# The first two groups of a cross-attention and feed-forward kernel go through a loop of their own; the regrouping of queries goes through memory

**Profiler page.** One profiled execution on the slowest core, in us unless ns is written; L12 is line 12 of the kernel. 1 busy time (PEld: TensorE's weight loads), 2 busy tenths in 40 slices (PEclk: granted clock), 3 DMA queues, 4 the chain that ended last, 5 costly groups with the idle time before them and its releaser, 6 DMA issues.

```text
span 1365.3 us, 19504 instructions
## 1 busy us (share of the span) xinstructions
PE 1236.2 (91%) x6224; PEld 634.0 (46%) x6224; DVE 816.8 (60%) x1424; ACT 629.1 (46%) x1122; POOL 292.3 (21%) x403
## 2 busy tenths in 40 slices
PE   2475799999999999999999999999999999999998
PEld 1233354544545454544545454454545445454543
DVE  4354466666666666666656666665666666665532
ACT  2142545545454545545444554545455454545332
POOL 4031212213121321313122221312122131212100
PEclk9987899999999999999999999999999999999999
DMA  9804032332424232332414233242323324141000
GB/s 216 146 18 101 23 89 67 98 81 80 99 71 99 73 95 69 99 80 87 98 57 103 72 94 75 87 100 74 94 67 101 78 84 96 64 100 48 9 31 31
DMA packets 82117, 111.16 MB, mean 81 GB/s; under 512 B 19936, under 2 KB 31200, under 8 KB 82016
## 3 DMA queue, kind: packets, MB, share of 16 engines
q1 hardware_dynamic: 78752, 106.77, 29.2%
q0 software_dynamic: 3264, 3.15, 2.4%
HBM read 34.87 MB, written 16.78 MB: 38 GB/s over the span
## 4 chain that ended last, share of the span: by engine, by line
PE 54%; SPq 21%; issue 10%; DVE 8%; DMA 4%; ACT 1%; POOL 1%; DVEq 0%; POOLq 0%; ACTq 0%
PE bank L579 13%; SPq L159 12%; PE bank L555 9%; PE bank L563 8%; PE bank L528 6%; SPq L165 5%; PE bank L505 4%; PE bank L492 4%; PE bank L471 4%; PE bank L509 4%; DMA qT<-xT_lo 3%; SPq L173 3%; DVE negmax L697 2%; DVE act_raw L748 1%; DVE neg_rcp L713 1%
## 5 line engine op out<-in xcount | busy, mean ns | idle before, releaser
L697 DVE TENSOR_REDUCE negmax<-bank 128x4 f32<-128x512 f32 x256 | 175.5, 689 | 189.6 <-PE bank L471 188.3
L359 ACT ACTIVATE gate<-bank 128x512 bf16<-128x512 f32 x256 | 152.2, 595 | 289.0 <-PE bank L555 288.9
L563 PE MATMUL bank<-xqT,wg 128*128 128x512 bf16 x1024 | 263.0, 379 | 3.8 <-DVE act_raw L748 2.4
L555 PE MATMUL bank<-xqT,wg 128*128 128x512 bf16 x1024 | 264.1, 380 | 0.0
L579 PE MATMUL bank<-wl,act_raw 128*128 128x512 fp8e4 x1024 | 255.3, 386 | 0.0
L325 ACT ACTIVATE probs<-bank 128x512 f32<-128x512 f32 x256 | 144.0, 592 | 203.8 <-PE bank L492 128.4
L748 DVE TENSOR_TENSOR act_raw<-bank,gate 128x512 fp8e4<-128x512 f32 x256 | 174.8, 683 | 41.5 <-PE bank L563 34.1
L251 POOL TENSOR_TENSOR attn_lo<-attn,attn_hi 128x512 fp32r<-128x512 f32 x64 | 81.9, 1280 | 536.9 <-ACT attn_hi L339 536.9
L471 PE MATMUL bank<-kbd,xT_hi 128*128 128x512 f32 x256 | 143.5, 561 | 18.1 <-DVE negmax L697 16.6
L563 PEld LDWEIGHTS bank<-xqT,wg 128*128 128x128 fp8e4 x1024 | 98.1, 98 | 130.2 <-DVE act_raw L748 13.7
L579 PEld LDWEIGHTS bank<-wl,act_raw 128*128 128x128 fp8e4 x1024 | 90.7, 99 | 121.2 <-issue 33.1
(11 more groups left out here) (60 smaller groups left out, 1435.0 us busy)
## 6 DMA issues: line engine op xcount, KB each, us to landing
qT<-xT_hi SPq DMA_DIRECT2D x512, 64.0 KB, 2.0
x_t<-in_x SPq DMA_DIRECT2D x64, 256.0 KB, 2.8
qT<-xT_lo SPq DMA_DIRECT2D x256, 64.0 KB, 2.0
kbd<-kT SPq DMA_DIRECT2D x256, 64.0 KB, 2.0
out<-out_t SPq DMA_DIRECT2D x64, 256.0 KB, 2.1
ctx_t<-in_ctx SPq DMA_DIRECT2D x16, 256.0 KB, 3.0
wg<-in_L_ffn_w_gating POOLq DMA_DIRECT2D x8, 256.0 KB, 16.6
act_raw<-in_L_xattn_Wc SPq DMA_DIRECT2D x1, 1024.0 KB, 7.4
```

Of the source, the lines that this page charges most:

```text
L359: nc.scalar.activation(gate[t % 2][:], g_bank[t % 2][:], ACT.Gelu_apprx_tanh).then_inc(gelu_done, 1)
L555: mm = nc.tensor.matmul(g_bank[m % 2][:], wg8[:, 0, c, m * P:(m + 1) * P], xqT[q % 2][:, c, :], start=(c == 0), stop=(c == KC - 1))
L563: mm = nc.tensor.matmul(f_bank[m % 2][:], wg8[:, 1, c, m * P:(m + 1) * P], xqT[q % 2][:, c, :], start=(c == 0), stop=(c == KC - 1))
L697: nc.vector.tensor_reduce(negmax[s % 2][:].rearrange("p (j g) -> p g j", j=J)[:, g, :], b[:].rearrange("p (j t) -> p j t", j=J), AX.X, ALU ...
```

**Old kernel.**

- span of the profiled execution: 1365.3 us
- its own time: 1367.13 us
- median of 3 runs: 1364.46 us
- busy: TensorE / VectorE / ScalarE / GpSimd: 1236.2 / 816.8 / 629.1 / 292.3 us
- mean granted TensorE clock: 0.978
- chain of waits: TensorE / SyncE queue / "issue" / VectorE / transfers: 54 / 21 / 10 / 8 / 4%
- SyncE queue, one issue in the chain: 0.59 us, about 0.63 us apart
- VectorE, one of each, 262 to 343 us: maximum / low half / `xn` / low keys / quantize: 0.690 / 0.687 / 0.533 / 0.281 / 0.751 us
- first normalisation: stats + aggregate: 0.682 + 0.182 us
- residual add, second normalisation: add + stats + aggregate: 0.681 + 0.695 + 0.182 us
- divide / turned maxima: 0.689 + 0.692 + 0.691 / 0.276 us

**Computes.**

```python
q = layernorm(x)                       # (64, 128, 512)
qh = q.reshape(b, s, 4, 4, 32).transpose(0, 2, 3, 1, 4)
kh = vh = ctx.reshape(b, s, 4, 32).transpose(0, 2, 1, 3)
probs = softmax(einsum('bghsd,bgtd->bghst', qh, kh) / sqrt(32))
o = einsum('bghst,bgtd->bghsd', probs, vh).transpose(0, 3, 1, 2, 4).reshape(b, s, 512)
x = x + o @ Wc.T + bc
h = e4m3(layernorm(x))
a = gelu(h @ e4m3(w_gating[0])) * (h @ e4m3(w_gating[1]))   # 2048 wide
x = x + e4m3(a) @ e4m3(w_linear)
```

**Patch.** A loop of ten steps (`STEPS`) ahead of the periods takes the eight sequences of the first two groups one behind the other: in step j sequence j is transposed and regrouped, j-1 gets its maxima, j-2 its scores, j-3 its values, and the first four also their projection and second normalisation (j-4, j-5, j-6). The periods then run from 0. In the loop other PSUM banks are used (all four maxima of a sequence in bank 5, queries in bank 0, keys in bank 1). The loads of the weights, earlier issued together, are issued one per step by GpSimd, which also clears `kbd`; the sorted copy of `Wc` lies in `x_t[2]`, and the third group of x is loaded later. For every sequence, in the loop and in the periods, each half of the queries is stored to a tile in DRAM with one transfer and read back with two (high) or one (low), instead of eight and four transfers from SBUF to SBUF.

```diff
+    hi_scratch = nc.dram_tensor("hi_scratch", [R, P, D], F32, kind="Internal").ap()
+    lo_scratch = nc.dram_tensor("lo_scratch", [R, P, D], F32, kind="Internal").ap()
...
+        def q_bank_of(s):
+            return bank[0] if s < 2 * R else q_bank
+        def k_bank_of(s):
+            return bank[1] if s < 2 * R else k_bank
+        def xq_bank_of(s):
+            return (bank[1] if s < R else k_bank)[:].bitcast(BF16)
+        def maxT_bank(s):
+            return bank[0] if s < 2 * R else emax_bank[1] if s % R != 2 else emax_bank[0]
+        def w_bank(j):
+            return (bank[4], bank[6], bank[7], bank[4])[j]
...
+        FILL = 2 * R
+        STEPS = FILL + 2
+        PERIODS = range(NQ)
+        def filled(s):
+            return 0 <= s < FILL
+        def first_quad(s):
+            return 0 <= s < R
...
                 sp.wait_ge(qhi_done, s + 1)
                 if s >= R:
                     sp.wait_ge(sc_done, G * (s - R) + G)
-                for j in range(J):
-                    for r in (0, 2):
-                        sp.dma_start(qT[s % R][r * HD:(r + 1) * HD, j].rearrange("d g t -> d (g t)").bitcast(F32),
-                                     xT_hi[s % R][j * HD:(j + 1) * HD, :].bitcast(F32)).then_inc(qhi_in[s % R], 16)
+                sp.dma_start(hi_scratch[s % R], xT_hi[s % R][:].bitcast(F32)).then_inc(qhi_out[s % R], 16)
             def queries_lo(s):
                 sp.wait_ge(qlo_done, s + 1)
-                for j in range(J):
-                    sp.dma_start(qT[s % R][HD:2 * HD, j].rearrange("d g t -> d (g t)").bitcast(F32),
-                                 xT_lo[j * HD:(j + 1) * HD, :].bitcast(F32)).then_inc(qlo_in, 16)
+                if s >= R:
+                    sp.wait_ge(sc_done, G * (s - R) + G)
+                sp.dma_start(lo_scratch[s % R], xT_lo[:].bitcast(F32)).then_inc(qlo_out, 16)
+            def queries_hi_back(s):
+                sp.wait_ge(qhi_out[s % R], 16 * (s // R + 1))
+                for r in (0, 2):
+                    sp.dma_start(qT[s % R][r * HD:(r + 1) * HD].rearrange("d j g t -> d j (g t)").bitcast(F32),
+                                 hi_scratch[s % R].rearrange("(j d) c -> d j c", j=J)).then_inc(qhi_in[s % R], 16)
+            def queries_lo_back(s):
+                sp.wait_ge(qlo_out, 16 * (s + 1))
+                sp.dma_start(qT[s % R][HD:2 * HD].rearrange("d j g t -> d j (g t)").bitcast(F32),
+                             lo_scratch[s % R].rearrange("(j d) c -> d j c", j=J)).then_inc(qlo_in[s % R], 16)
             def keys_spread(s):
                 sp.wait_ge(kT_done, s + 1)
...
                 if s + XS * R < NB:
                     load_x(s + XS * R)
-            for k in range(R):
+            load_x(0)
+            load_ctx(0)
+            for k in range(1, R):
                 load_x(k)
-            load_ctx(0)
             sp.dma_start(wc_f32, Wc.rearrange("(r p) c -> p r c", p=P)).then_inc(wc_in, 16)
-            for k in range(R):
-                load_x(R + k)
-            load_ctx(1)
             sp.dma_start(bc_rows[:], bc.rearrange("(a n) -> a n", a=1).broadcast_to([P, D])).then_inc(bc_in, 16)
-            for k in range(R):
-                load_x(2 * R + k)
-            sp.wait_ge(c_dve, 5)
+            sp.wait_ge(c_dve, 3)
+            for j in range(STEPS):
+                if filled(j):
+                    queries_hi(j)
+                    queries_lo(j)
+                if j < R:
+                    load_x(R + j)
+                if j == 1:
+                    load_ctx(1)
+                if filled(j):
+                    queries_hi_back(j)
+                    queries_lo_back(j)
+                    if j == 0:
+                        sp.wait_ge(c_pool, 5)
+                    keys_spread(j)
+                if filled(j - 1):
+                    maxima(j - 1)
+                if R <= j < 2 * R:
+                    if j == R:
+                        sp.wait_ge(wc_turned, J)
+                    load_x(R + j)
+                if j == 2 * R:
+                    sp.wait_ge(pv_done, R)
+                    load_ctx(2)
+            sp.wait_ge(pv_done, FILL)
+            load_ctx(3)
             for n in PERIODS:
                 a = (n + 2) * R
                 if quad(n + 2):
...
                             queries_hi(a + m // 3)
                         if m in (3, 6, 9, 12):
                             queries_lo(a + m // 3 - 1)
+                            queries_hi_back(a + m // 3 - 1)
+                        if m in (5, 8, 11):
+                            queries_lo_back(a + m // 3 - 1)
                         if m in (3, 6, 12):
                             keys_spread(a + {3: 0, 6: 1, 12: 2}[m])
                         if m == 13:
+                            queries_lo_back(a + 3)
                             maxima(a)
                     keys_spread(a + 3)
                     maxima(a + 1)
...
             pool.wait_ge(c_pool, 2)
             nc.gpsimd.affine_select(out=ident_f[:], in_=ident_f[:], compare_op=ALU.not_equal, fill=1.0,
                                     base=0, pattern=[[-1, P]], channel_multiplier=1).then_inc(c_pool, 1)
+            for i in range(2):
+                nc.gpsimd.memset(kbd[i][:].rearrange("p j g t -> p (j g t)").bitcast(F32), 0.0).then_inc(c_pool, 1)
             def rstd_first(s):
                 i = s % R
...
                 pool.wait_ge(xn_done, s + 1)
                 nc.gpsimd.tensor_tensor(x_of(s), x_of(s), bc_rows[:], ALU.add).then_inc(xb_done, 1)
+            def load_gating(k):
+                mat, c = k // KC, k % KC
+                pool.dma_start(wg8[:, mat, c, :], w_gating[mat, c * P:(c + 1) * P, :]).then_inc(wg_in, 16)
+            def load_linear(c):
+                pool.dma_start(wl8[:, 4 * c:4 * c + 4, :],
+                               w_linear[512 * c:512 * c + 512, :].rearrange("(m p) d -> p m d", p=P)).then_inc(wl_in, 16)
             rstd_first(0)
             rstd_first(1)
-            for mat in range(2):
-                for c in range(KC):
-                    pool.dma_start(wg8[:, mat, c, :], w_gating[mat, c * P:(c + 1) * P, :]).then_inc(wg_in, 16)
-            for c in range(4):
-                pool.dma_start(wl8[:, 4 * c:4 * c + 4, :],
-                               w_linear[512 * c:512 * c + 512, :].rearrange("(m p) d -> p m d", p=P)).then_inc(wl_in, 16)
+            for j in range(STEPS):
+                if filled(j + 2):
+                    rstd_first(j + 2)
+                if filled(j):
+                    bias(j)
+                    load_gating(j)
+                if filled(j - 3) and j - 3 < 6:
+                    attn_low(j - 3)
+                if first_quad(j - 4):
+                    rstd_second(j - 4)
+                if j >= FILL:
+                    rstd_first(j)
+                    load_linear(2 * (j - FILL))
+                    load_linear(2 * (j - FILL) + 1)
             for n in PERIODS:
                 a, b = (n + 2) * R, (n + 1) * R
                 for m in range(MC):
...
                     act.wait_ge(o_done, s - 1)
                 nc.scalar.activation(y16[s % 2][:], d_bank[s % 2][:], ACT.Copy).then_inc(y_done, 1)
-            weights_hi()
+            keys_hi(0)
+            for j in range(STEPS):
+                if filled(j):
+                    queries_hi(j)
+                if filled(j + 1):
+                    keys_hi(j + 1)
+                if first_quad(j - 6):
+                    turned(j - 6)
+                if filled(j - 2):
+                    exp(j - 2, 0)
+                    exp(j - 2, 1)
+                if filled(j):
+                    keys_turned(j)
+                if j == 2:
+                    for c in range(J):
+                        weights_hi(c)
+                if filled(j - 3):
+                    reciprocal(j - 3)
+                if filled(j - 2):
+                    exp(j - 2, 2)
+                if first_quad(j - 5):
+                    widen(j - 5)
+                if filled(j - 3) and j - 3 < 6:
+                    attn_high(j - 3)
+                if filled(j - 2):
+                    exp(j - 2, 3)
+            reciprocal(FILL - 1)
             for n in PERIODS:
                 a, b, f = (n + 2) * R, (n + 1) * R, n * R
                 if n == 0 or (n > 0 and quad(n + 1)):
...
                 if g == 0:
                     pe.wait_ge(kbd_in[s % 2], 16 * J * (s // 2 + 1))
                     pe.wait_ge(qhi_done, s + 1)
-                if i < 2:
+                if filled(s):
+                    b = bank[5]
+                    if (s, g) != (0, 0):
+                        pe.wait_ge(max_done, G * s + g)
+                elif i < 2:
                     b = max_bank
                     if i == 0 and g == 0 and s >= R:
                         pe.wait_ge(attn_done, s)
...
                 pe.wait_ge(exp_done, G * s + G)
                 if s >= 1:
                     pe.wait_ge(attn_done, s)
-                if s % R == 0:
```

(149 more changed lines are left out.)

33 lines of the change are left out of this document (17 added, 16 removed).

**Effect.** New time over old: 0.9538, so faster.

| | before | after |
|---|---|---|
| median (runs) | 1364.55 us (4) | 1300.7 us (4), 1300.2 to 1301.07 |
| ratio of the times, 95% interval | | 0.9538 (0.9517 to 0.9558) |
| span of the profiled execution | 1365.3 us | 1298.6 us |
| first gating matmul starts | 161.26 us | 126.43 us |
| from there to the end | 1204.0 us | 1172.2 us |

A forecast was written before the change was run, and what follows sets the result against it. It took TensorE to set the pace in full periods (77.64 of 81 us busy) and nothing to be full in the fill. 1364.5 - 45 (fill) - 32 (periods) = 1287, raised to 1292 us, range 1268 to 1324.

The forecast's parts named there:

- The fill, 45 us: Before the first gating matmul: ten new steps let it start at about 116 us, 45 us earlier.
- both dangers: In the fill: each step may pay a longer round trip or a low TensorE clock; 1287 raised to 1292 us.
- The weights, "needed only then": In the fill: the paced weight loads are needed only at the first gating matmul; no size given.
- The periods, 32 us: In each of 14 periods, 2.3 us of TensorE's stop ahead of the first scores goes, 32 us in all.
- The queue as the reason: In the periods: 17 SyncE issues per sequence become 10, so the maxima go out about 3 us earlier.
- The low half's buffer: At the low half: VectorE waits for its transfer, 97.3 us in all; after the change for one store only.
- The way to slower: In 14 periods: stores and reads back hold the queue, maxima 4.5 us later, 1383 us; chance of slower 0.03.

**Why the prediction was nearly right, and which steps of it missed.**

The forecast was 1292 us (1268 to 1324) and the kernel took 1300.7. It forecast two gains, 45 us in the fill (all that comes before the first gating matmul) and 32 us in the periods behind it. Measured were 34.8 and 31.8. The first was counted too high; the second agrees by luck in part, as shown below.

**The main cause.** Two nearly equal gains that add up. In the fill, the first gating matmul starts at 126.4 instead of 161.3 us; with the new fill alone it starts at 126.8, with the regrouping through memory alone at 152.9. About half of that gain is the weight loads spread over the steps (16.7 us), the rest the other parts of the new fill. In the periods, the regrouping through memory takes 30.4 us away when it is put alone into the kernel before, and 25.8 us when the new fill is there already. Its main part is that the SyncE queue is free when the first row of maxima of a group is ready: it goes out 0.3 us after its copy began, not 3.7 to 5.0 us, and the scores no longer wait for it. Sending this row ahead of four other transfers in the kernel before, with nothing else changed, gave 22 of the 31.8 us.

**The fill, 45 us: the mis-sized term.** The prediction gave 12 to 12.5 us to each of the four fullest steps; they took 12.2, 14.4, 11.3 and 14.2. Its sum of 116 us, with 9 us before the first step, leaves 57 to 59 us for the other six together; they took 66.9, and the start 7.5. The timeline of the kernel after shows the first place (L533 are the query transposes that begin steps 1 and 2, L582 the first product for the maxima, in step 1):

```profile
11.40 1.12 PE L533 MATMUL bank<-ident_f,xn 128*128 128x128 f32 x4 [2.01 <-DVE xn L820]
...
21.63 0.80 PE L582 MATMUL bank<-kbd,xT_hi 128*128 128x512 f32 x1 [8.27 <-DMA kbd<-kT]
...
29.61 1.09 PE L533 MATMUL bank<-ident_f,xn 128*128 128x128 f32 x4 [0.46 <-DVE negmaxT L851]
```

Step 1 lasted 18.2 us, of which TensorE waited 8.27 for the key copies of the first sequence, since the transfer engines had the 1 MB of `Wc`, the loads of x and the paced weights at the same time (DMA share 0.97 to 1.05 from 12 to 30 us). The two last steps took 19.3 us:

```profile
116.87 0.28 PE L592 MATMUL bank<-ident_f,negmax 128*16 128x128 f32 x1 [0.56 <-DVE negmax L842]
...
118.78 0.27 DVE L851 CAST negmaxT<-bank 16x128 fp32r<-16x128 f32 x1
...
119.08 0.52 SPq L217 DMA_DIRECT2D qT<-negmaxT  x1
...
121.06 1.19 PE L605 MATMUL bank<-qT,kT 97*128 97x512 f32 x2 [3.66 <-issue]
```

TensorE has the last maxima turned at 117.15 us (L592), but VectorE does a division of 2 us first, copies them at 118.78 (L851), the queue sends them at 119.08, and the scores (L605) start at 121.06 after a stop of 3.66 us; from 120 to 126 us the granted clock is 0.50, the lower level. The prediction had named both dangers, a longer round trip and a low clock, and put 5 us on them; the fill came out 10 us longer than its sum. How much of that the clock cost is not shown: the old fill took 161.3 us at a mean granted clock of 0.87 and 161.5 us at 0.71 (the kernel before with the row of maxima moved). The Trainium skill, page "TensorE: Matmul & The Clock Gate", section "HAM oscillation — how this bites in real kernels", describes a kernel that waits for transfers between its batches of matmuls and falls back to the low clock each time. The trace agrees in part: the granted clock goes up and down in the fill (0.50, 0.75, 0.53, 0.90, 0.95, 0.50 in the windows of 6 us from 42 to 78 us), but TensorE waits there for VectorE as well as for transfers.

**The weights, "needed only then": no price was given, and there was one.** The prediction said of the paced weight loads only that they are needed when the fill ends. No matmul waited for them. But issued at once they stand in the way of the small transfers on which the first sequences depend: with the twelve loads unpaced the kernel after took 1316.7 us and the fill 143.1. Pacing is thus about half of the gain of the fill (16.7 us). The rest of the new fill, the order sequence by sequence with its banks and its later loads of x, is the other half (18.2); its parts were not tried apart. The Trainium skill, page "DMA: Bandwidth & Descriptors", section "Queues, rings and completion order", says that each transfer engine takes turns between the queues that have work for it, a packet at a time. The store that was read back only after 17 us instead of 8 agrees with it, though no run shows the turns themselves.

**The periods, 32 us: one term too large and one missing, which cancel.** The prediction took a stop of 2.30 us, seen in one period, for the stop of all 14, and all of it away. The 14 stops ahead of the first scores were 1.37 to 2.85 us, 26.0 us in all, and 13.3 us of stops remain, 0.95 us per period, for a gating product on VectorE. That is 12.7 us and not 32. All waits of TensorE together fell by 20.3 us. The other 11.1 us are matmuls that ran faster, which goes with the clock: in six of 14 periods a stretch at the lower level followed the stop (0.87 and 0.71 in two windows of 4 us of one of them), after the change in none. The prediction didn't count that. So the size of this term came out right by luck; its cause, the row of maxima that goes out late, was right.

**The queue as the reason: right, but by its time and not by the number of issues.** The prediction argued with 17 issues per sequence against 10. Seven tiny issues more per sequence changed nothing (1300.9 us), since the queue was then busy 7.7 us per sequence and sequences come 9.1 to 10.2 us apart. Twelve more, 10 us per sequence, made the kernel slower than before (1406.7 us, 82.3 us of stops ahead of the scores). The direct regrouping asks 4.97 + 2.49 + 2.43 = 9.9 us, the third term for the key copies. That it is the lateness of one row, and not the load as such, is shown by the kernel before with only this row moved ahead of four key copies: 1347.5 us, 22 us fewer in the periods. The Trainium skill, page "Perfetto Trace Analysis", section "What "DMA-bound" means", names the issuing engine's sequencer, solid with DMA slices, as one of the things that a kernel can be bound by; in the kernel before the queue issued without a pause from 252.1 to 294.4 us, in the half of a period that regroups queries, while the transfer engines were busy 41% of that time, which agrees.

**The low half's buffer, named beside the queue: no gain by itself.** VectorE waited 97.3 us for it. With two buffers in the kernel before these waits went, and the kernel took 1369.4 us, not less than before (ratio 1.0037, 1.001 to 1.0063). TensorE's waits on the residual fell from 9.6 to 4.6 us, but its stops ahead of the scores grew from 26.0 to 36.6, since the row of maxima still went out late. The same 5 us of residual waits are gone after the change, so the buffer may have a part in the 9.6 us that the moved row leaves; the two were not tried together.

**The way to slower** (stores and reads back hold the queue) didn't come: over the periods the queue waited 14.8 us in all for the stores of high halves, and still sent the row of maxima 0.3 us after its copy began.

What stays open: the 9.6 us of the periods between the kernel before with the row moved and the kernel after. The waits on the residual are 5 of them; the other 4 to 5 were not tried alone. Open too is what decides whether the clock falls behind a stop of about 2 us.

**What to carry to other kernels.**

In this kernel the issuing queue cost nothing at 7.7 us of issues per sequence, with the sequences 9.1 to 10.2 us apart, and 106 us at 10 us per sequence. So add up issue time, not issues, compare it with the spacing of the tiles, and put the smallest and most urgent transfer ahead of the bulky ones before anything is rebuilt. In a fill, loads that nobody needs yet are not free: spread them. Read a stop in all periods and not in one. And price it with the stretch of lower clock that may follow.

**What the runs showed of the hardware.**

An issue on the SyncE queue took about 0.62 us for a direct transfer of 32 rows of 2 KB between SBUF tiles, 0.34 us for a store of 128 rows to memory, 0.45 us for one of 32 rows of 64 bytes and for a read back of 256 KB. The store of a high half landed in a median of 2.0 us and its read back in 3.7 us. The transfer engines carried a mean of 111 instead of 81 GB/s, and the periods still got shorter. The loads of 256 KB on the GpSimd queue landed in a median of 7.7 us (gating weights) and 7.2 us (output weights) when paced, and 15.7 and 34.3 us when sent at once. The stops of TensorE of 0.95 us left the granted clock at 1.00 in all 14 periods; of those of 1.37 to 2.85 us six of 14 were followed by a mean of 0.57 to 0.69 over the next 4 us, and one of 2.30 us was not; from 0.6 us after the start behind one of 5.75 us it was 0.50 for 4 us.
